# Smaller TensorE steps for values and projection, and the output's x part in eight pieces behind the last values

## The edit

- `values` takes a third number, k, and makes one of the two parts of the inputs; `project` takes a third number and makes four of the eight head pairs. The products and their sums are the same.
- `outx` takes a second number, k. All eight pieces now stand behind the last values, several between recurrent steps. Before, tile 0 stood ahead of the values of pair 31, tile 1 behind them, tile 2 behind `recur:54` and tile 3 behind the last recurrent step; now only the second half of tile 3 stands there.
- Tiles 0 and 2 use a values bank, tile 1 the attention bank, tile 3 the other values bank; ScalarE copies tiles 0 to 2 out in place of VectorE.
- The lists of all four engines and the order of the loads are new. The first values weight is issued ahead of patches 4 to 7, the second stays behind patch 7. `gates:8` stands ahead of `start:58`, no longer behind `recur:59`.

```diff
-LOADS = ("x0 tok0 tok1 x1 x2 tokb x3 x4 x5 x6 x7 v0 v1 q0 q1 x8 x9 k0 own0 k1 own1 out0 own2 x10 x11 out1 own3 x12 "
+LOADS = ("x0 tok0 tok1 x1 x2 x3 v0 tokb x4 x5 x6 x7 v1 q0 q1 x8 x9 k0 k1 out0 out1 x10 own0 ffn0 own1 own2 x11 ffn1 "
...
-        "turnp:14 gates:6 start:48 recur:48 outx:0 attend:28 start:49 recur:49 values:31:0 turnp:15 start:50 recur:50 "
-        "attend:29 values:31:1 start:51 recur:51 attend:30 project:6:0 outx:1 start:52 recur:52 attend:31 project:6:1 "
-        "start:53 recur:53 lay:6 project:7:0 project:7:1 start:54 lay:7 recur:54 outx:2 turn_own:6 start:55 recur:55 "
-        "gates:7 start:56 recur:56 start:57 recur:57 turn_own:7 start:58 recur:58 start:59 recur:59 gates:8 start:60 "
-        "recur:60 start:61 recur:61 start:62 recur:62 start:63 recur:63 outx:3 state_out"
...
+        "recur:47 values:30:1:0 turnp:14 values:30:1:1 gates:6 start:48 recur:48 attend:28 values:31:0:0 start:49 "
+        "recur:49 values:31:0:1 attend:29 start:50 recur:50 turnp:15 values:31:1:0 values:31:1:1 start:51 recur:51 "
+        "project:6:0:0 project:6:0:1 attend:30 project:6:1:0 project:6:1:1 start:52 recur:52 lay:6 attend:31 outx:0:0 "
+        "start:53 recur:53 project:7:0:0 project:7:0:1 project:7:1:0 project:7:1:1 start:54 lay:7 recur:54 outx:0:1 "
+        "outx:1:0 turn_own:6 start:55 recur:55 gates:7 start:56 recur:56 turn_own:7 outx:1:1 start:57 recur:57 gates:8 "
+        "start:58 recur:58 start:59 recur:59 outx:2:0 start:60 recur:60 outx:2:1 start:61 recur:61 outx:3:0 start:62 "
+        "recur:62 start:63 recur:63 outx:3:1 state_out"
...
         def before_tanh(n):
-            return (p_v[n - OWN_BANK[0]] if n in OWN_BANK else wide(("outx", n)))[:, 0:DIM]
+            return (p_v[0], p_attn, p_v[0], p_v[1])[n][:, 0:DIM]
...
-            def values(p, hf):
-                pe.wait_ge(turn_lo, p // 2 + 1)
-                for k in range(KD):
-                    last = mm3(p_v[hf][:, :], part(zt, lambda t: t[:, k, p % ZB, :]),
-                               part(vw, lambda t: t[:, k, 512 * hf:512 * hf + 512]), k == 0, k == KD - 1,
-                               ready=None if k > 0 else (v_lo[hf], p) if p > 0 else (w_lo, weight_count("v1")))
-                last.then_inc(v_done[hf], 1)
+            def values(p, hf, k):
+                if k == 0:
+                    pe.wait_ge(turn_lo, p // 2 + 1)
+                last = mm3(p_v[hf][:, :], part(zt, lambda t: t[:, k, p % ZB, :]),
+                           part(vw, lambda t: t[:, k, 512 * hf:512 * hf + 512]), k == 0, k == KD - 1,
+                           ready=None if k > 0 else (v_lo[hf], p) if p > 0 else (w_lo, weight_count("v1")))
+                if k == KD - 1:
+                    last.then_inc(v_done[hf], 1)
...
+            def outx(n, k):
                 o = before_tanh(n)
-                pe.matmul(o, ones[:], rowb[:, GATES + DIM:BIASES], start=True, stop=False,
-                          skip_group_check=apart)._wait_ge(own_lo, LAST_IN[n] + 1)
-                for k in range(KD):
-                    last = mm3(o, part(z2t, lambda t: t[:, n, k, :]), part(ffnw, lambda t: t[:, k, GATES:GATES + DIM]),
-                               False, k == KD - 1 and not apart, apart)
-                if not apart:
+                if k == 0:
+                    pe.wait_ge(*((v_lo[0], PAIRS), (late_lo, PAIRS - LATE_ATTEND), (outx_read, 1), (v_lo[1], PAIRS))[n])
+                    pe.matmul(o, ones[:], rowb[:, GATES + DIM:BIASES], start=True, stop=False,
+                              skip_group_check=True)._wait_ge(own_lo, LAST_IN[n] + 1)
+                last = mm3(o, part(z2t, lambda t: t[:, n, k, :]), part(ffnw, lambda t: t[:, k, GATES:GATES + DIM]), False, False, True)
+                if k == KD - 1 and n < TILES - 1:
                     last.then_inc(outx_done, 1)
...
+            def outx(n):
+                act.activation(xo[:, n, :], before_tanh(n), ACT.Copy, scale=1 / SW)._wait_ge(outx_done, n + 1).then_inc(outx_read, 1)
...
-            def outx(n):
-                dve.tensor_scalar(xo[:, n, :], wide(("outx", n))[:, 0:DIM], 1 / SW, None, ALU.mult
-                                  )._wait_ge(outx_done, n + 1).then_inc(outx_read, 1)
```

More of the change, by code:

```diff
@@ L280 @@
 SCHEDULE = {engine: steps_in(text) for engine, text in ORDER.items()}
-OWN_BANK = (3,)
-LAST_TILES = (0, 1, 2, 3)
 BANKS = {"turn": "t", "turn_own": "t", "turnp": "t", "lay": "t", "score": "a", "attend": "a", "query": "w", "fold": "w",
-         "project": "w", "outx": "w", "state_out": "w"}
+         "project": "w", "state_out": "w"}
 FILLS = [fill for step in SCHEDULE["pe"] for fill in (
     [(*step, 0), (*step, 1)] if step[0] == "fold" else [step] if step[0] == "query" else
-    [] if step[0] == "project" and step[2] > 0 or step[0] == "outx" and step[1] in OWN_BANK else [step[:2]])]
+    [] if step[0] == "project" and step[2:] != (0, 0) else [step[:2]])]
 USES = {bank: [step for step in FILLS if BANKS.get(step[0]) == bank] for bank in "taw"}
@@ L308, in reader @@
             "fold": ("fold_lo", folds_through(*step[1:]) if kind == "fold" else 0),
-            "project": ("project_read", n + 1), "lay": ("laid_read", n + 1), "outx": ("outx_read", n + 1)}[kind]
+            "project": ("project_read", n + 1), "lay": ("laid_read", n + 1)}[kind]
 def weight_count(name):
@@ L470, in read_out @@
                     "late_lo": late_lo, "query_lo": query_lo, "fold_lo": fold_lo, "project_read": project_read,
-                    "laid_read": laid_read, "outx_read": outx_read}[name], count
+                    "laid_read": laid_read}[name], count
         def lows_of(p):
@@ L528, in _ @@
                     patches(int(load[1:]))
-            for at, n in enumerate(LAST_TILES[:-1]):
-                sp.wait_ge(fin, at + 1)
+            for n in range(TILES - 1):
+                sp.wait_ge(fin, n + 1)
                 sp.dma_start(out[n * P:(n + 1) * P, :], hown[:, n, :]).then_inc(stored, 16)
@@ L728, in attend, with project @@
                 last.then_inc(att_done, 1)
-            def project(r, d):
+            def project(r, d, part_of_heads):
                 n = ROWS[r]
-                if d == 0:
+                if d == part_of_heads == 0:
                     if r == 0:
@@ L737, in project @@
                 o = wide(("project", r))[:, d * P:d * P + n]
-                bias = pe.matmul(o, rowb[:, GATES + d * P:GATES + (d + 1) * P], ones[:, 0:n], start=True, stop=False)
-                if d == 0:
-                    through = FIRST_OF[r] + ROW_GROUPS[r]
-                    bias._wait_ge(*((late_lo, through - LATE_ATTEND) if through > LATE_ATTEND else (att_lo, through)))
-                for j in range(HP):
+                if part_of_heads == 0:
+                    bias = pe.matmul(o, rowb[:, GATES + d * P:GATES + (d + 1) * P], ones[:, 0:n], start=True, stop=False)
+                    if d == 0:
+                        through = FIRST_OF[r] + ROW_GROUPS[r]
+                        bias._wait_ge(*((late_lo, through - LATE_ATTEND) if through > LATE_ATTEND else (att_lo, through)))
+                for j in range(HP // 2 * part_of_heads, HP // 2 * (part_of_heads + 1)):
                     last = mm3(o, part(outw, lambda t: t[:, j, d * P:(d + 1) * P]), part(att, lambda t: t[:, r % 2, j, 0:n]),
                                False, j == HP - 1)
-                if d == KD - 1:
+                if d == KD - 1 and part_of_heads == 1:
                     last.then_inc(project_done, 1)
@@ L790, in gates @@
                             False, False, True)
-            def outx(n):
-                apart = n in OWN_BANK
-                if apart:
-                    pe.wait_ge(v_lo[n - OWN_BANK[0]], PAIRS)
-                else:
-                    take("outx", n)
-                o = before_tanh(n)
-                pe.matmul(o, ones[:], rowb[:, GATES + DIM:BIASES], start=True, stop=False,
-                          skip_group_check=apart)._wait_ge(own_lo, LAST_IN[n] + 1)
-                for k in range(KD):
-                    last = mm3(o, part(z2t, lambda t: t[:, n, k, :]), part(ffnw, lambda t: t[:, k, GATES:GATES + DIM]),
-                               False, k == KD - 1 and not apart, apart)
-                if not apart:
+            def outx(n, k):
+                o = before_tanh(n)
+                if k == 0:
[4 more added lines that the diff above has]
+                if k == KD - 1 and n < TILES - 1:
                     last.then_inc(outx_done, 1)
@@ L840, in state_out @@
                 take("state_out")
-                for n, o in (None, wide(("state_out",))[:, 0:DIM]), *((n, before_tanh(n)) for n in OWN_BANK[::-1]):
+                for n, o in (None, wide(("state_out",))[:, 0:DIM]), (TILES - 1, before_tanh(TILES - 1)):
                     for half, wgt in ((0, 0), (0, 1), (1, 0)):
@@ L1004, in _ @@
                      "fold": fold, "score": score, "exp": exp, "turnp": turnp, "attend": attend, "late": late_attend, "project": project,
```

(19 more changed lines are left out.)

## The program it belongs to

```python
h = patches(x) @ tok_W.T + tok_b                  # 64 images x 64 tokens x 256, 768 inputs each
z = layernorm(h)
q, k, v = split(z @ W_qkv.T)                      # 16 heads of 64
dots = q @ k.T * 256 ** -0.5                      # only the top 6 of 64 are kept
h = h + softmax(top(dots)) @ relu(v) @ W_out.T + b_out
z = layernorm(h)
for t in range(64):                               # over the images, one after the other
    f, i, g = sigmoid(z[t] @ wf.T + c @ uf.T + bf), sigmoid(...), tanh(...)
    c = f * c + i * g
h = h + tanh(z @ wo.T + c @ uo.T + bo)            # c: the last state, the same for all images
```

## The kernel as it stood

| | before |
|---|---|
| time, median of 3 runs | 316.99 us (316.73 to 318.48) |
| the profiled execution's own time | 318.37 us |
| span of its slowest core (core 4) | 316.8 us |
| spans of all cores | 311.0 to 316.8 us |
| TensorE busy | 301.2 us, 95% |
| VectorE, ScalarE, GpSimd busy | 242.9, 185.4, 141.6 us |
| granted clock of TensorE, mean of the core | 0.934 |
| granted clock at 100 to 295 us; 295 to 300 us; from 300 us on | 0.99 to 1.00; 0.67; 0.50 |

### Its profile

The page is one execution under the profiler, slowest core; times in us unless marked ns, Lnnn a source line. Parts: engine busy times, 40 slices in busy tenths (PEclk is TensorE's granted clock), DMA queues, the critical chain, the costliest instruction groups (busy, mean ns, idle before and its releaser), DMA issues.

```text
span 316.8 us, 13862 instructions; the slowest of 8 cores (311.0 to 316.8 us)
## 1 busy us (share of the span) xinstructions
PE 301.2 (95%) x5670; PEld 235.5 (74%) x5670; DVE 242.9 (77%) x850; ACT 185.4 (59%) x424; POOL 141.6 (45%) x285
## 2 busy tenths in 40 slices
PE   6796999999999999999999999999999999999775
PEld 4684767777778877777797788796777787778763
DVE  5647978997977848888849698899798768898434
ACT  4538878896457737648557458656564755452111
POOL 0085973673765774735755343541653222200000
PEclk9988888899889999999999999999999999999755
DMA  6999993100511132100006000010000000000002
GB/s 166 259 232 354 316 291 120 57 2 4 152 40 72 53 103 56 57 4 5 4 4 204 5 6 5 7 52 4 4 3 6 4 4 5 2 4 2 5 2 68
DMA packets 8579, 21.75 MB, mean 69 GB/s; under 512 B 1474, under 2 KB 2626, under 8 KB 8516
## 3 DMA queue, kind: packets, MB, share of 16 engines
q1 hardware_dynamic: 8372, 20.73, 22.1%
q10 hardware_dynamic: 144, 0.13, 0.1%
HBM read 19.80 MB, written 0.52 MB: 64 GB/s over the span
## 4 chain that ended last, share of the span: by engine, by line
PE 84%; DVE 6%; DMA 6%; ACT 1%; SPq 1%; issue 1%; POOL 0%; DVEq 0%
PE p_v L602 9%; PE p_v L606 9%; PE p_v L605 9%; PE p_embed L602 6%; PE p_embed L606 5%; PE p_embed L605 5%; PE p_gates L814 5%; PE p_gates L832 5%; PE p_wide L673 4%; DMA xf<-in_x 3%; PE p_attn L721 3%; DMA stage<-in_v_w 3%; PE p_wide L602 2%; PE p_wide L606 2%; PE p_wide L605 2%; PE p_turn L635 2%
## 5 line engine op out<-in xcount | busy, mean ns | idle before, releaser
L538 POOL TENSOR_TENSOR xs_lo<-xf,xs_hi 128x256 f16<-128x256 f32 x81 | 57.8, 734 | 18.3 <-ACT xs_hi L910 18.3
L602 PE MATMUL p_v<-vw_hi,zt_hi 128*128 128x512 f16 x128 | 49.7, 389 | 2.5 <-DVE vw_lo L1022 2.5
L606 PE MATMUL p_v<-vw_hi,zt_lo 128*128 128x512 f16 x128 | 49.6, 388 | 0.0
L605 PE MATMUL p_v<-vw_lo,zt_hi 128*128 128x512 f16 x128 | 49.6, 388 | 0.0
L602 PE MATMUL p_embed<-tokw_hi,xs_hi 128*128 128x256 f16 x168 | 47.3, 282 | 1.5 <-DVE tokw_lo L1022 1.5
L606 PE MATMUL p_embed<-tokw_hi,xs_lo 128*128 128x256 f16 x168 | 47.4, 282 | 0.0
L605 PE MATMUL p_embed<-tokw_lo,xs_hi 128*128 128x256 f16 x168 | 47.3, 282 | 0.0
L928 ACT ACTIVATE vn_hi<-p_v 128x512 f16<-128x512 f32 x64 | 37.7, 594 | 16.3 <-PE p_v L606 15.9
L1022 DVE SCALAR_TENSOR_TENSOR vn_lo<-p_v,vn_hi 128x512 f16<-128x512 f32 x64 | 43.5, 682 | 2.1 <-ACT vn_hi L928 1.5
L910 ACT ACTIVATE xs_hi<-xf 128x768 f16<-128x768 f32 x32 | 26.7, 838 | 12.0 <-DMA xf<-in_x 5.3
L997 ACT ACTIVATE gt<-pre 128x48 f32<-128x48 f32 x54 | 13.0, 241 | 34.6 <-DVE pre L1161 34.4
(11 more groups left out here) (197 smaller groups left out, 1013.2 us busy)
## 6 DMA issues: line engine op xcount, KB each, us to landing
xf<-in_x SPq DMA_DIRECT2D x32, 384.0 KB, 4.9
stage<-in_v_w SPq DMA_DIRECT2D x2, 512.0 KB, 8.6
stage<-in_q_w SPq DMA_DIRECT2D x2, 512.0 KB, 11.2
stage<-in_k_w SPq DMA_DIRECT2D x2, 512.0 KB, 10.9
hown<-h SPq DMA_DIRECT2D x64, 8.0 KB
stage<-in_out_w SPq DMA_DIRECT2D x2, 512.0 KB, 8.4
stage<-in_ffn_w SPq DMA_DIRECT2D x2, 512.0 KB, 7.8
stage<-in_rec_w SPq DMA_DIRECT2D x2, 512.0 KB, 6.0
```

What stands on the lines that cost most here:

```text
L538: low = pool.tensor_tensor(xs[1][:, p % XS, cut], xf[:, p % XB, cut], xs[0][:, p % XS, cut], ALU.subtract)
L602: first = pe.matmul(o, sh, mh, start=start, stop=False, skip_group_check=skip)
L605: pe.matmul(o, sh, ml, start=False, stop=False, skip_group_check=skip)
L606: return pe.matmul(o, sl, mh, start=False, stop=stop, skip_group_check=skip)
```

## Measured

The kernel needs nearly the same time, 0.47% less.

The changed kernel takes 316.30 us (median of 20 runs) against 317.76 us (20 runs) of the kernel before: ratio 0.9953, 95% interval 0.9938 to 0.9968, so 1.5 us (1.0 to 2.0) faster. 314.5 us was forecast, from 317.0, which is 2.5 us less.

What follows compares the result with a forecast made beforehand. TensorE, busy for 95% of the span, was taken as the limit where the change acts hardest. 317.0 - 1.5 (start) - 0.8 (x part) - 0.5 (last tile) = 314.2, taken as 314.5 us for a small new stall; range 311.8 to 317.3 us.

Steps and rivals of the forecast that it cites:

- The start gives 1.5 us of the 2.5 us wait for the second values weight: Before the first values step: issuing the first values weight ahead of four patch loads saves 1.5 of TensorE's 2.5 us wait.
- Smaller steps and new dense lists give nothing: Dense part: cutting values and projection into smaller steps removes no matmul, so the new orders give nothing by themselves.
- Tiles 0 and 1 leave 1.5 us of full TensorE and cost half of it again in the tail, net 0.8 us: Output's x part: 14 matmuls, 1.5 us, leave the dense part and return as partly hidden tail fillers; net gain 0.8 us.
- Half of the last tile ahead of the last step gives 0.5 us: Between last recurrent step and state's product: half of seven matmuls remains, the state's rows become the limit; 0.5 us gained.
- The clock stays at 0.50 in the tail: Recurrent tail: TensorE's clock is 0.50, and too few fillers are added to count on more.
- A small new stall, 0.3 us: Somewhere unnamed in the kernel: allowance for a small new stall, raising the forecast from 314.2 to 314.5 us.

## Looking back

### Why the prediction was right in direction and too large

The kernel became faster because the output's x part left the full stretch of TensorE and went into gaps of the recurrent tail. From recurrent step 48 to the last matmul the slowest profiled core took 36.5 us and takes 34.9 us (the median core 36.1 and 34.9), and the whole kernel became 1.5 us faster (317.76 to 316.30 us). With that part alone put into the kernel before, a core's median span on a second chip fell by 1.2 us (311.0 to 309.8), with the order of the dense part untouched. On the slowest core of the first chip the rest cancels: first values step 0.3 us later, step 0 then 1.4 us sooner, about what the clock alone explains there, steps 0 to 48 0.6 us longer, and 0.5 us more behind the last matmul.

That the rest gives nothing is not shown, though. With everything but the output's part changed, the median span fell by 1.1 us on the second chip (311.0 to 309.9), and with the whole change by 1.6 us (311.4 to 309.8). The two parts don't add up, and how much of the 1.5 us belongs to the head stays open, between nothing and 1 us.

Point by point:

- *The start gives 1.5 us of the 2.5 us wait for the second values weight.* This step failed, and it is most of the error: the start gave nothing. The wait for the weight (0.8 to 3.2 us by core) went, but the first values step came at 28.5 us against 28.1 before. The load list put the embedding bias behind that weight, so it landed at 16.3 us; VectorE's first read-out moved from 12.2 to 16.4 us, and TensorE waited 2.1 to 3.4 us at its third embedding. Behind that wait seven of eight cores were at clock 0.50 for 3.4 us or more, which cost 1.7 us again (256-column matmuls every 0.21 in place of 0.11 us); they started the values at 27.9 us or later, the eighth at 27.0 us. The prediction followed the weight alone and did not ask what the reordered queue made later. The bias back in front gave only about 0.5 us beside the changed kernel, and a wait for the read-out of 0.9 to 2.5 us stayed; VectorE's new list has the read-out behind patch 3 as well, which is the likely reason, but that order was not undone.
- *Smaller steps and new dense lists give nothing.* Half right. Cutting the steps costs nothing: with only that done, steps 0 to 48 took 40.6 and 138.1 us as before. The new lists do change things: 1.1 us more for the same work between steps 0 and 48, and up to 2.8 us less between the first values step and step 0 (62.1 to 62.5 us, old list 62.3 to 64.9, on cores of the second chip, all but one of them at clock 1.00). The two are of one size. What in the new lists costs the 1.1 us was not isolated.
- *Tiles 0 and 1 leave 1.5 us of full TensorE and cost half of it again in the tail, net 0.8 us.* The mechanism holds, the term was too small. Steps 48 to 52 fell by 1.0 us (9.8 to 8.8) and steps 52 to 63 didn't grow in the median (22.4 to 22.2), so the net is 1.2 us. A piece with its bias row doesn't delay the steps: with four matmuls in the gap they still come every 1.86 us, as the 24 matmuls behind take 0.67 in place of 0.80 us.
- *Half of the last tile ahead of the last step gives 0.5 us.* The state's product does begin 0.5 us sooner behind the last step (0.99 in place of 1.51 us), but its first six matmuls take 1.47 in place of 1.29 us, and the last matmul ends only 0.3 us sooner (3.9 in place of 4.2 us at clock 0.50), and not at all in the median (3.9 against 3.8), as the clock had come back on some cores before.
- *The clock stays at 0.50 in the tail.* Right for most of it: it fell at 296.7 us on the slowest core before and at 294.4 us after, and the steps keep their 1.86 us. When it falls matters, which the prediction left out: where it fell at 283 to 286.5 us, steps 52 to 63 took 23.2 to 23.4 us in place of 22.2 (one core of the changed kernel on the first chip, three on the second).
- *A small new stall, 0.3 us.* The new stall was 2.6 us, with 1.7 us of clock behind it, and stood where a gain was booked.

With the measured sizes: start +0.4, head and dense lists together +0.9 to -1.7 (-0.2 to -2.8 by core, then +1.1), tail -1.2 to -1.6. The tail alone is the size of what was measured, 1.0 to 2.0 us less; the other terms are as large each and pull both ways, and the range leaves room for up to 1 us from them.

### What to carry to other kernels

When a load is moved ahead in a queue, list everything it passes and who needs that first: here a 128 KB bias, passed by a 512 KB weight, landed at 16.3 us, and a wait of 2.6 us for it stood where one of 2.5 us for the weight had gone. Count with a wait of TensorE what its clock does behind it: here 1.7 us beside 2.6 us. Products that nothing waits for belong in the gaps of a chain whose steps wait for each other. Take the pitch of the chain (the time from one step to the next) with and without them: here a piece of 0.86 us went into 0.74 us of idle time, and the pitch stayed 1.86 us. When a change has several parts, put each in alone and read both by the same measure: here each alone gave 1.1 to 1.2 us and both together 1.6 us. Lists and loads that were fitted to each other must be undone together: with the new lists kept and only the first values weight put back in its old place, the cores ran about 5 us longer than before the change (315.7 against 311.0 us).

### What the runs showed of the hardware

TensorE's granted clock has a value between its two levels of 1.2 and 2.4 GHz in the windows: 0.81, mostly for 6 to 28 us at a time and nearly all in the first 100 us on the first chip, and for 160 us on the second. One execution of the kernel with only the output's part moved had it on core 7 and not on core 1, for the same list of work (columns: stretch, length, busy time of TensorE, its weight loads, VectorE, ScalarE and GpSimd, granted clock, share of the DMA engines, GB/s):

```profile
33.00:192.00 159.00, 159.00 (x2485) 118.24 (x2483) 112.34 (x351) 98.72 (x213) 85.58 (x168) 0.82 0.25 76
```

```profile
33.00:192.00 159.00, 158.99 (x3004) 125.09 (x3002) 132.33 (x435) 110.27 (x247) 97.08 (x190) 1.00 0.24 79
```

Core 7 starts 2,485 matmuls in 159 us where core 1 starts 3,004, and ends 24 us later (332.1 against 308.4 us), while TensorE counts as busy all the time on both. The Trainium skill, "TensorE: Matmul & The Clock Gate", Part 1, has a peak-current limiter that takes a whole die to 13/16 of the clock once three of its cores run dense matmuls, and holds it while the load lasts. The value agrees (0.8125 against 0.81). The extent doesn't: cores 6 and 7 had it while cores 4 and 5 of their die stood at 1.00 under the same load, and it ended at 200 us, in the middle of the dense part. What sets it off isn't settled by these runs.

The level of 0.50 came behind a wait of TensorE at the start, but not behind every one. In the changed kernel it came on seven of eight cores, on either chip, behind waits of 2.0 to 3.6 us. With the output's part put back at its old places, the start is the same, and three cores waited 2.3 to 3.3 us and stayed at 1.00.
